# v multiplied by the channel weights as it is turned, and the input split on GpSimd and turned by DMA transposes

## The edit

The input's halves are made in pixel layout: GpSimd, which already normalised the input, now also copies it to fp16 (xa_pix), copies two groups of 32 channels beside the 96, and subtracts for the low half (xb_pix). Two DMA transposes from SyncE's queue turn [128 pixels x 4 x 128] into xa and xb; the two DMAs that filled the outer 32 partitions go, the three row moves into xr stay. TensorE's four turns of the input, ScalarE's copy and VectorE's subtraction go.

The channel weights are applied first: `mix_v` multiplies v by them with v as the stationary operand, so that the product comes out in pixel layout, in the three banks of wide_ps; `divide_v` reads it there. The turn of v, `weigh_channels`, its two evacuations (`attended`) and the second, rotated projection matrix go, and `project` reads u_sb in one matmul. VectorE computes the channel weights at the end of the slot of their scores, and waits for `mix_v`, which stands in TensorE's next slot, before it divides. The orders of TensorE, ScalarE and VectorE are adapted.

The diff, cut to its core:

```diff
@@ -110,6 +110,8 @@
         ln_var, ln_log, ln_y, ln_ta, ln_tb, ln_r, ln_nb = (
             sb(f"ln_{n}", [128, 2, NQ]) for n in ("var", "log", "y", "ta", "tb", "r", "nb"))
         xn = [sb("xn1", [128, NQ, C]), sb("xn2", [128, NQ, C], FP8)]
+        xa_pix = sb("xa_pix", [128, NQ, 128], FP16)
+        xb_pix = sb("xb_pix", [128, NQ, 128], FP16)
         ident_q = sb("ident_q", [128, 128], FP8)
         x1_pix = sb("x1_pix", [128, NQ, C])
         xa = sb("xa", [128, 2, PX], FP16)
...
@@ -293,12 +296,21 @@
                                  v2_sb[i * PC:(i + 1) * PC, side, :]).then_inc(s_v[side], 16)
                 sp.dma_start(v_sb[PC:2 * PC, side, :], kv_sb[C:C + PC, side, :]).then_inc(s_v[side], 16)
 
+            def turn_input(a):
+
+                after(sp, "cvb", a - 2)
+                side = a % 2
+                after(sp, "xh_ex", a, 2)
+                sp.dma_start_transpose(xa[:, side, :].rearrange("p (j n) -> p j n", j=NQ),
+                                       xa_pix[:, :, :].rearrange("p j c -> p (j c)")).then_inc(s_xt[side], 16)
+                after(sp, "xh_lo", a)
+                sp.dma_start_transpose(xb[:, side, :].rearrange("p (j n) -> p j n", j=NQ),
+                                       xb_pix[:, :, :].rearrange("p j c -> p (j c)")).then_inc(s_xt[side], 16)
+
             def move_thirds(a):
 
-                after(sp, "xh_hi", a)
                 side = a % 2
-                sp.dma_start(xa[C:128, side, :], xa[E:2 * E, side, :]).then_inc(s_thirds[side], 16)
-                sp.dma_start(xb[C:128, side, :], xa[0:E, side, :]).then_inc(s_thirds[side], 16)
+                sp.wait_ge(s_xt[side], 16 * TURNED * (a // 2 + 1))
                 for dy in STEPS:
                     r0, r1 = max(0, -dy), WS - max(0, dy)
                     sp.dma_start(by_pair(xr[(dy + 1) * E:(dy + 2) * E, side, :])[:, :, r0:r1, :],
...
@@ -633,12 +631,6 @@
                     nc.vector.scalar_tensor_tensor(ln_nb[:, i, :], ln_mv[:, i, :, 0], -1.0, ln_r[:, i, :],
                                                    ALU.mult, ALU.mult).then_inc(done["lnnb"], 1)
 
-            def lower_input(a):
-
-                after(dve, "xh_hi", a)
-                nc.vector.tensor_tensor(xb[0:C, a % 2, :], conv_ps[1][0:C, :], xa[0:C, a % 2, :],
-                                        ALU.subtract).then_inc(done["xh_lo"], 1)
-
             def sum_squares(n, half, sq_name, name):
 
                 after(dve, sq_name, n)
...
@@ -839,12 +831,13 @@
             def divide_v(s):
 
                 after(dve, "rz_sp", s)
-                after(dve, "vps", s)
+                after(dve, "mvps", s)
+                after(dve, "ups", s - 1)
                 nc.vector.tensor_tensor(
-                    vn[:, :, :].rearrange("p w (h d) -> p (w h) d", d=HD),
-                    turn_ps[:, 0, 0:NQ * C].rearrange("p (h d) -> p h d", d=HD),
-                    rz_sp[:, :, :, :].rearrange("p w r a -> p (w r a)").unsqueeze(2)
-                    .to_broadcast([128, NW // 2 * HEADS, HD]), ALU.mult).then_inc(done["vn"], 1)
+                    vn[:, :, :, :].rearrange("p r w (a d) -> p r (w a) d", d=HD),
+                    wide_ps[:, :, 0:NW // 2 * PC].rearrange("p r (h d) -> p r h d", d=HD),
+                    rz_sp[:, :, :, :].rearrange("p r w a -> p r (w a)").unsqueeze(3)
+                    .to_broadcast([128, PAIRS, NW, HD]), ALU.mult).then_inc(done["vn"], 1)
 
             def second_heads(m):
 
...
@@ -884,23 +874,23 @@
                     shift_scores(s)
                 if live(n):
                     norm_k(n)
-                if live(a):
-                    lower_input(a)
+                if live(m):
+                    add_input(m)
                 if live(b):
                     dve.wait_ge(s_xp[b % XB], 16 * (b // XB + 1))
                     statistics(1, b, lambda j: xp[:, b % XB, j, :])
                 if live(c):
                     sum_squares(c, 0, "qsq", "qss")
-                if live(m):
-                    add_input(m)
                 if live(s):
                     channel_sums(s)
                     channel_inverse(s)
+                    channel_weights(s)
+                    turn_weights(s)
                 setup_between(b, s)
+                if live(m):
+                    statistics_2(m)
                 if live(g):
                     hidden_bias(g)
-                if live(m):
-                    statistics_2(m)
                 if b > 0 and (live(b) or live(m)):
                     variances(b)
                 if live(s):
...
@@ -965,9 +952,22 @@
 
             def normalise(u):
                 after_set(pool, "lnnb", u)
+                after(pool, "xh_lo", u - 1)
                 for j in range(NQ):
                     nc.gpsimd.tensor_scalar(xn[0][:, j, :], xp[:, u % XB, j, :], ln_r[:, 0, j:j + 1],
                                             ln_nb[:, 0, j:j + 1], ALU.mult, ALU.add).then_inc(done["xn1"], 1)
+
+            def halves(u):
+
+                if u > 0:
+                    pool.wait_ge(s_xt[(u - 1) % 2], 16 * TURNED * ((u - 1) // 2 + 1))
+                after(pool, "xn1", u, NQ)
+                nc.gpsimd.tensor_copy(xa_pix[:, :, 0:C], xn[0][:, :, :]).then_inc(done["xh_hi"], 1)
+                after(pool, "xh_hi", u)
+                nc.gpsimd.tensor_copy(xa_pix[:, :, C:128], xa_pix[:, :, E:2 * E]).then_inc(done["xh_ex"], 1)
+                nc.gpsimd.tensor_copy(xb_pix[:, :, C:128], xa_pix[:, :, 0:E]).then_inc(done["xh_ex"], 1)
+                nc.gpsimd.tensor_tensor(xb_pix[:, :, 0:C], xn[0][:, :, :], xa_pix[:, :, 0:C],
+                                        ALU.subtract).then_inc(done["xh_lo"], 1)
 
             def position_bias(s):
 
...
@@ -1086,16 +1081,31 @@
                         if w == NW - 1:
                             last.then_inc(done["sp"], 1)
 
+            def mix_v(m):
+
+                after(pe, "aT_ch", m)
+                gathered(pe, m)
+                after(pe, "f16", m - 3)
+                after_latest(pe, ("h16", m - 2), ("p_sp", m, PAIRS))
+                for i in range(NW // 2):
+                    for h in range(2):
+                        w = 2 * i + h
+                        for r in range(PAIRS):
+                            ch = slice(r * PC, (r + 1) * PC)
+                            last = mm(wide_ps[h * NP:(h + 1) * NP, r, i * PC:(i + 1) * PC],
+                                      v_sb[ch, m % 2, w * NP:(w + 1) * NP], aT_ch[ch, m % 2, h * NW // 2 + i, :],
+                                      start=True, stop=True)
+                last.then_inc(done["mvps"], 1)
+
             def weigh_v(m):
 
                 after(pe, "vn", m)
-                after_latest(pe, ("h16", m - 2), ("p_sp", m, PAIRS))
                 for w in range(NW // 2):
                     for r in range(PAIRS):
                         for h in range(2):
                             px = slice(h * NP, (h + 1) * NP)
                             last = mm(wide_ps[r * PC:(r + 1) * PC, h, w * 2 * NP:(w + 1) * 2 * NP],
-                                      vn[px, w, r * PC:(r + 1) * PC],
+                                      vn[px, r, w, :],
                                       p_sp[px, m % 2, r, w, :, :].rearrange("p a n -> p (a n)"),
                                       start=True, stop=True)
                 last.then_inc(done["ups"], 1)
...
@@ -1118,26 +1128,6 @@
                 parted(pe, s)
                 after(pe, "qn", s)
                 scores(s)
-
-            def weigh_channels(m):
-
-                after(pe, "u1", m)
-                after(pe, "aT_ch", m)
-                after(pe, "g_ch", m + 1)
-                if live(m + 3):
-                    after(pe, "v2", m + 3)
-                    after(pe, "x2q", m - 1)
-                else:
-                    after(pe, "xs2", m - 1)
-                for pair in range(NW // 2):
-                    for r in range(PAIRS):
-                        ch = slice(r * PC, (r + 1) * PC)
-                        for half in range(2):
-                            i, to = half * (NW // 2) + pair, (r + half) % PAIRS
-                            bank = turn_ps[:, 1, :] if half else conv_ps[2]
-                            last = mm(bank[to * PC:(to + 1) * PC, pair * NP:(pair + 1) * NP], aT_ch[ch, m % 2, i, :],
-                                      u_sb[ch, i * NP:(i + 1) * NP], start=True, stop=True)
-                last.then_inc(done["attps"], 1)
 
             def turn_normalised(g, bank):
 
...
@@ -1165,19 +1155,21 @@
 
             def project(m):
 
-                after(pe, "att_sb", m, 2)
-                for half, rows_in in enumerate((projT, proj_nextT)):
-                    last = mm(by_half(conv_ps[2][0:C, :])[:, :, half, :], rows_in,
-                              att_sb[:, half * PX // 2:(half + 1) * PX // 2].rearrange("p (i n) -> p i n", n=NP),
-                              start=True, stop=True)
-                last.then_inc(done["yps"], 1)
```

(119 more changed lines are left out.)

6 lines of the change are left out of this document (removed).

## The computation

```python
# x: [1, 96, 512, 512]; windows of 8 x 8 pixels (N = 64), 6 heads of 16 channels
qkv = conv3x3_depthwise(qkv_w @ layernorm_over_channels(x) + qkv_b) + dw_b     # per window, zero padded
q, k, v = split(qkv)                                    # [head, 16, N] each
q, k = (q * scale) / norm(q), k / norm(k)               # norms over the pixels
attn_ch = softmax(q @ k.T * temperature)                # [head, 16, 16]
attn_sp = softmax(q.T @ k + relative_bias)              # [head, N, N]
out = (attn_ch @ v) @ attn_sp                           # [head, 16, N]
x = x + proj_w @ out + proj_b
x = x + linear2(relu(linear1(layernorm(x))))            # operands in fp8 e5m2, sums in fp16
```

## Where the time went without the edit

| what | before |
|---|---|
| median of three runs | 1205.47 us |
| span of the profiled execution (core 3; the cores span 1195.2 to 1204.6) | 1204.6 us |
| PE (TensorE matmul) busy | 1107.6 us, 92% |
| PEld (weight loads) busy | 728.7 us, 60% |
| DVE (VectorE) busy | 919.8 us, 76% |
| ACT (ScalarE) busy | 897.1 us, 74% |
| POOL (GpSimd) busy | 423.8 us, 35% |
| granted TensorE clock, core 3 | 0.967 |
| DMA queue q1, share of 16 engines | 26.2% |

### Profiler output for the unedited kernel

The page is one execution under the profiler, slowest core; times in us unless marked ns, Lnnn a source line. Parts: engine busy times, 40 slices in busy tenths (PEclk is TensorE's granted clock), DMA queues, the critical chain, the costliest instruction groups (busy, mean ns, idle before and its releaser), DMA issues.

```text
span 1204.6 us, 59471 instructions; the slowest of 8 cores (1195.2 to 1204.6 us)
## 1 busy us (share of the span) xinstructions
PE 1107.6 (92%) x22534; PEld 728.7 (60%) x22534; DVE 919.8 (76%) x3020; ACT 897.1 (74%) x1808; POOL 423.8 (35%) x521
## 2 busy tenths in 40 slices
PE   1899999999999999999999999999999999999654
PEld 0566666666666666666666666666666666666431
DVE  5378887888788877887887777888788878887551
ACT  1358878887888787878888868887888788878544
POOL 2133433333333333333434333343334333433311
PEclk9999999999999999999999989999999999999755
DMA  5132233223322332233223223222322332222100
GB/s 147 43 84 50 74 72 75 57 73 74 76 55 73 74 76 55 73 75 74 54 74 76 67 53 78 67 60 73 76 60 69 73 76 58 72 61 62 37 22 20
DMA packets 127163, 80.39 MB, mean 67 GB/s; under 512 B 87265, under 2 KB 110017, under 8 KB 126785
## 3 DMA queue, kind: packets, MB, share of 16 engines
q1 hardware_dynamic: 125746, 75.63, 26.2%
q10 hardware_dynamic: 1136, 0.96, 0.3%
HBM read 27.29 MB, written 12.58 MB: 33 GB/s over the span
## 4 chain that ended last, share of the span: by engine, by line
PE 83%; ACT 6%; issue 5%; SPq 2%; DVE 2%; DMA 2%; POOL 0%; ACTq 0%; POOLq 0%; DVEq 0%
PE conv_ps L1037 17%; PE conv_ps L1038 17%; PE wide_ps L1083 6%; PE conv_ps L1040 6%; PE conv_ps L1061 6%; PE wide_ps L1097 5%; PE turn_ps L1068 5%; PE wide_ps L1163 4%; ACT p_sp L412 4%; PE wide_ps L1192 3%; PE turn_ps L1111 3%; PE conv_ps L1138 3%; PE conv_ps L1074 2%; PE conv_ps L1068 2%; PE conv_ps L1152 2%
## 5 line engine op out<-in xcount | busy, mean ns | idle before, releaser
L1037 PE MATMUL conv_ps<-xa,conv_a 128*128 128x448 f16 (+2 forms) x1152 | 399.1, 346 | 1.9 <-DVE xb L639 1.4
L1038 PE MATMUL conv_ps<-xb,conv_b 128*128 128x448 f16 (+2 forms) x1152 | 397.9, 345 | 0.0
L980 POOL TENSOR_TENSOR p_sp<-p_sp,rel_exp 128x512 f32<-128x512 f32 x192 | 238.8, 1270 | 235.9 <-ACT p_sp L412 235.9
L969 POOL TENSOR_SCALAR xn<-xp,ln_r,ln_nb 128x96 f32<-128x96 f32 x256 | 107.6, 435 | 348.8 <-DVE ln_nb L633 348.8
L1037 PEld LDWEIGHTS conv_ps<-xa,conv_a 128*128 128x128 f16 x1152 | 112.3, 97 | 94.5 <-issue 3.2
L1038 PEld LDWEIGHTS conv_ps<-xb,conv_b 128*128 128x128 f16 x1152 | 112.9, 98 | 86.9 <-issue 1.8
L989 POOL TENSOR_TENSOR o_sb<-x,fb 96x512 f32<-96x512 f32 x64 | 73.9, 1155 | 192.2 <-DVE fb L859 192.2
L371 ACT ACTIVATE xn<-x_pix,ln_nb,ln_r 128x96 fp8e5<-128x96 f32 x256 | 98.5, 455 | 43.8 <-DVE ln_nb L633 43.8
L471 ACT ACTIVATE hq<-hb 128x1536 fp8e5<-128x1536 f16 x64 | 94.9, 1483 | 37.1 <-DVE hb L812 37.1
L818 DVE TENSOR_REDUCE z_sp<-p_sp 128x24 f32<-128x1536 f32 x64 | 112.2, 1753 | 3.7 <-POOL p_sp L980 2.5
L412 ACT ACTIVATE p_sp<-wide_ps 128x512 f32<-128x512 f32 x192 | 100.9, 598 | 10.1 <-PE wide_ps L1083 6.5
(11 more groups left out here) (116 smaller groups left out, 2338.1 us busy)
## 6 DMA issues: line engine op xcount, KB each, us to landing
xp<-x_pix SPq DMA_DIRECT2D x64, 192.0 KB, 3.6
kx<-kn SPq DMA_DIRECT2D x384, 32.0 KB, 2.0
xc<-x_chan SPq DMA_DIRECT2D x64, 192.0 KB, 3.0
out<-o_sb SPq DMA_DIRECT2D x64, 192.0 KB, 2.6
v_sb<-qv_sb SPq DMA_DIRECT2D x64, 64.0 KB, 2.6
v_sb<-v_sb SPq DMA_DIRECT2D x256, 16.0 KB, 2.2
v_sb<-kv_sb SPq DMA_DIRECT2D x64, 64.0 KB, 2.8
xr<-xa SPq DMA_DIRECT2D x128, 28.0 KB, 1.9
```

Of the source, the lines that this page charges most:

```text
L969: nc.gpsimd.tensor_scalar(xn[0][:, j, :], xp[:, u % XB, j, :], ln_r[:, 0, j:j + 1], ln_nb[:, 0, j:j + 1], ALU.mult, ALU.add).then_inc(done ...
L980: nc.gpsimd.tensor_tensor(weights, weights, table.unsqueeze(1).to_broadcast([128, NW // 2, 2 * NP]), ALU.mult).then_inc(done["pb"], 1)
L1037: mm(dst, conv_a[:, dy + 1, cols(dx)], shifted(xa), start=(k == 0), stop=False)
L1038: mm(dst, conv_b[:, dy + 1, cols(dx)], shifted(xb), start=False, stop=False)
```

## Measured

New time over old: 1.0441, so slower.

| what | before | after |
|---|---|---|
| median of the runs of one comparison | 1204.56 us | 1258.36 us (1253.05 to 1260.7, 4 runs) |
| ratio, with its 95% interval | | 1.0441 (1.0409 to 1.0473) |
| span of the profiled execution | 1204.6 us | 1259.1 us (core 6; the cores span 1233.3 to 1259.1) |
| TensorE busy | 1107.6 us | 1077.3 us |
| VectorE, ScalarE, GpSimd busy | 919.8, 897.1, 423.8 us | 939.6, 820.6, 560.9 us |

The change is slower by 4.4%. The last row splits the 54.5 us between the two spans: 63 periods longer by 0.76 us make 48, and a first unit that is 8.3 us later, less 1.6 us at the end, makes the rest.

What follows compares the result with a forecast made beforehand. TensorE was taken to bound the kernel, with 83% of the last chain. Savings of 1.1 to 1.3 us a unit, 70 to 83 over 64 units, less some 8 for new waits and a longer start, gave 1137 us, range 1100 to 1185.

Steps and rivals of the forecast that it cites:

- should come off the time almost whole: TensorE's stream, units between 600 and 760 us: hardly a pause in about 17.5 us each, so removed work nearly all becomes saved time.
- The sum itself: TensorE's work and the waits for two ScalarE passes: 1.1 to 1.3 us saved a unit, 70 to 83 over 64 units.
- The groups came out as priced: TensorE's groups: one projection matmul for two saves an estimated 0.1 us a unit; channel mixing, 6.5 against 6.2 over nine, a draw.
- The turns of the input: TensorE's four turns of the normalised input, removed: 5.4 us over nine units, 0.60 each.
- about when it does now: Input's chain, GpSimd to row moves: if each transpose lands in 2 to 3 us, its end, near 650, hardly moves.
- The rival named in one sentence: SyncE's transposes over 8 us each or blocking their queue: TensorE waits some 2 us a unit, about 1260 us; slower, chance 0.12.
- ScalarE loses 1.3 us and VectorE 0.7 us a unit; neither bounds.: ScalarE and VectorE streams: work falls by 1.3 and 0.7 us a unit, and neither engine limits the time.
- has the room: GpSimd, in the chain delivering the input: four added operations, some 2.5 us by its present rates, fit.

## Afterwards

### Why the prediction was wrong

The forecast was 1137 us, 1100 to 1185; the time is 1258.4, 4.4% slower than before. The main cause is that the change loaded two in-order streams that TensorE's had hidden, SyncE's queue of transfers and VectorE's program, beyond what a unit of TensorE's work covers: with four of SyncE's transfers per unit left out the kernel took 1219.3 us, and with VectorE's order mended as well 1201.9.

- Work taken from TensorE's stream "should come off the time almost whole". This is the step that failed. TensorE was busy for 92% of the span and held 83% of the chain, with 17.4 us per unit. But 83% of a chain says what ended last, not by how much. In the changed kernel TensorE stands idle 84.8 us longer than before: it waits 64.2 us for the row moves of the input, for 9.8 before, and 29.7 us for the divided v, for none. With the mix of v alone and VectorE's order mended the kernel took 1207.2 us, ratio 1.0002; with both streams relieved, by leaving out four transfers per unit and reordering VectorE, the whole change took 1201.9, ratio 0.9976, a period of 17.33 us for 17.42. What ended last then was a ring from the divided v over the output layer, the hidden layer, ScalarE's two conversions and the refined statistics back to the divided v, 16.83 us in the period read. One of its links, the output layer's wait for the divided v, was brought by the change, and TensorE still waits 28.3 us there; so how far under TensorE the next limit lay before the change stays open.

- The sum itself, 1.1 to 1.3 us of TensorE's work a unit, 70 to 83 us, was too large. With the four transfers left out and the clock all but that of the kernel before (0.964 for 0.967 on the cores read), TensorE is busy 52.7 us less, 0.82 a unit. The groups came out as priced (the projection 9.2 us over nine units for 10.1, the mix 6.7 for 6.5 and 6.3), but a group's busy time overlaps that of its neighbours: over the kernel before they add up to 1801 us, where TensorE was busy 1107.6. The turns of the input, priced at 0.60 us a unit or 38 in all, took 13.7 us with them when they alone went.

- The two transposes and the row moves behind them end "about when it does now". The latency was put nearly right (medians of 2.3 and 3.3 us to landing over the run, 2 to 3 forecast), but only the input's own chain was added up, not SyncE's time. SyncE issues everything in order at about 0.6 us a transfer and 1.2 a transpose, and before the row moves it stands still until the second transpose has landed, 20.8 us over nine units. Two transposes more, two moves fewer and this wait are 3.6 us a unit, and SyncE had stood idle for other engines for 28.6 us in nine units, 3.2 each. In the period read it took 18.64 us with no slack. With the transposes alone the kernel took 1244.4 us, and 75% of its last chain was SyncE's queue and that landing; with four transfers per unit left out, this half came down to a ratio of 1.0155, and the whole change from 1258.4 to 1219.3. The rival named in one sentence, transposes that hold up the queue until TensorE waits, at 1260 us, is what happened by this half; it deserved far more than 0.12, and SyncE's timeline of one unit is what prices it. That its 1260 is so close to 1258.4 is luck: it had TensorE wait some 2 us a unit for its input alone, and the row moves cost it 54 us more than before in the whole run, 0.85 a unit; another 29.7 us it waited for the divided v, of which the rival says nothing.

- "ScalarE loses 1.3 us and VectorE 0.7 us a unit; neither bounds." For VectorE this failed. Its busy share of 76% hid that its idle time was small waits in fixed places, and that one of them was filled by the channel weights. The change moved those (0.86 us) into the full part of the stream, left a hole of 0.72 us and one of 0.38, and made TensorE wait for the divided v, 64.6 us over the run with the mix alone, which took 1244.5 us. With 1.1 us of statistics put into the hole that wait was 30.5 us and the time 1207.2. That is 37 us from one order; the 30.5 that are left are about what the mix saves TensorE, 27.7.

- GpSimd gains four operations, some 2.5 us, and "has the room". They took 2.0 us and it has the room (busy 45%), but they are not free: the kernel before with these four operations added, unused, took 1218.7 us, ratio 1.0099, and VectorE's fp16 bias add beside them went from 349 to 800 ns, 28.9 of the 31.1 us by which VectorE's busy time grew. The Trainium skill, page "SBUF — State Buffer", section "Summary: rules for kernel authors", has the rule for it: where VectorE is in a 2-port mode, or has two SBUF inputs while GpSimd reads SBUF, whichever issues second is blocked until the first has finished. The traces agree as far as they go, for both operations that stretched beside GpSimd: the fp16 add (815 ns, too, with the transposes alone and four transfers left out), and the channel weights with two SBUF inputs, 438 to 994 ns in the changed kernel. The channel weights were moved by the change to where GpSimd multiplies the spatial weights, work that is not new, and took 706 ns there with none of the four operations.

- The parts do not add: 3.0% for the transposes alone, 3.1% for the mix alone, 4.4% together. Two streams that run side by side would give the longer of the two, not the sum; no run takes apart why it is more than that here. Part of it is the clock: after pauses of TensorE the granted clock stood at 1.2 GHz for about three microseconds in some units, and the mean clock of the cores fell from 0.969 to 0.954. With the four transfers left out it was 0.967, and the same TensorE instructions were busy 22.4 us less, an upper estimate of what the clock cost. SyncE was never relieved with all of the work kept: the kernels that show it leave out a third of v's gather.

### What to carry to other kernels

Before pricing work taken off the longest engine, add up one period of every in-order stream, the queue that issues the transfers included: its issue times, and the waits that stand in it. What a stream waits for other engines in that period is its slack, 3.2 us of 17.4 on SyncE here; what the change moves onto it, waits included, is a loss as soon as it is more than that, 3.6 here. Price removed work by the engine's total and not by the groups' busy times, which overlap (52.7 us for 70 to 83 here). A wait for a landing in the middle of an issuing queue costs the whole queue, and moving the transfer that waits behind others can close a longer ring: issuing six other moves ahead of the three row moves took 1258 us to 1358. When an operation is moved out of a place where its engine had to wait anyway, put something else there; 1.1 us of statistics in the hole that the channel weights had left were worth 37 us with the mix alone. The Trainium skill, page "DMA: Bandwidth & Descriptors", section "Rules for kernel authors", says that spreading transfers over several issuing engines brings no bandwidth and only saves issue time of the sequencer; here issue time is just what bound, but no run here tried a second issuing engine.

### What the runs showed of the hardware that was not expected

- A transpose of [128 x 512] fp16 from SBUF to SBUF holds SyncE for 1.2 us when it is issued (medians 1229 and 1200 ns over the changed kernel), twice a plain move between SBUF tiles (medians 583 to 613), and lands after 2.3 us (xa) and 3.3 us (xb, behind it) on the median.
- A plain issue on SyncE now and then took 1.43 us in place of 0.6 (656.42 and 669.90 us in the changed kernel).
- A VectorE instruction of 349 ns took 800 ns on the mean when it stood beside GpSimd operations, with the same data and shape.
- After TensorE had paused 1.2 and 1.4 us within some five microseconds, and again after one pause of 2.2 us, its granted clock went from 1.00 to 0.50 and stayed there for about three microseconds; in the mix alone, where its longest wait from 600 to 760 us was 1.3 us, all eight windows of 20 us showed 1.00.
